# Merging weight loads and coarsening stores in a two-layer attention and expert kernel

## What was changed

Three places change. The input is loaded in 16 DMAs of half a row group each, where it was 8. The output is stored in 16 DMAs of four chunks each, where it was 32 of two. The two expert weights of a routed pair are loaded by one DMA into both halves of `wr_b`, where each half had its own; the shared pair is loaded as before.

```diff
@@ load_x_fp32
         for g in range(G):
-            P.add("gpsimd", lambda e, g=g: e.dma_start(
-                out=self.xs[:, g, :], in_=ap[g * 128:(g + 1) * 128, :]),
-                writes=tuple(self.xs_r[g]), dma=True)
+            for ch in range(0, NCH, 4):
+                P.add("gpsimd", lambda e, g=g, ch=ch: e.dma_start(
+                    out=self.xs[:, g, ch * TC:(ch + 4) * TC],
+                    in_=ap[g * 128:(g + 1) * 128, ch * TC:(ch + 4) * TC]),
+                    writes=tuple(self.xs_r[g][ch:ch + 4]), dma=True)
@@ store_out_fp32
-        for ch in range(0, NCH, 2):
+        for ch in range(0, NCH, 4):
             for g in range(G):
                 P.add("gpsimd", lambda e, g=g, ch=ch: e.dma_start(
-                    out=ap[g * 128:(g + 1) * 128, ch * TC:(ch + 2) * TC],
-                    in_=self.xs[:, g, ch * TC:(ch + 2) * TC]),
-                    reads=tuple(self.xs_r[g][ch:ch + 2]), dma=True)
+                    out=ap[g * 128:(g + 1) * 128, ch * TC:(ch + 4) * TC],
+                    in_=self.xs[:, g, ch * TC:(ch + 4) * TC]),
+                    reads=tuple(self.xs_r[g][ch:ch + 4]), dma=True)
@@ phase_moe
         for p in range(9):
             shared = (p == 8)
-            for i, eidx in enumerate((2 * p, 2 * p + 1) if not shared else (0, 1)):
-                src = wrap[eidx] if not shared else wsap[eidx]
-                self.load_w(src, wr_b[:, i, :, :], wr_rs[i], G, 1024,
-                            scale=None if not shared else 0.5)
+            if not shared:
+                pair = wrap[2 * p:2 * p + 2].rearrange("i (kg p) m -> p i kg m", p=128)
+                P.add("gpsimd", lambda e, pair=pair: e.dma_start(out=wr_b[:], in_=pair),
+                      writes=(wr_rs[0], wr_rs[1]), dma=True)
+            else:
+                for i in range(2):
+                    self.load_w(wsap[i], wr_b[:, i, :, :], wr_rs[i], G, 1024, scale=0.5)
```

## The computation

```python
# L0_ffn, 16 routed experts (top 2 gates), 2 shared ones; all experts are multiplied by their gate
xe = jnp.einsum('bsd,eod->bseo', u, Wr) + br
routed = jnp.einsum('bse,bseo->bso', g_topk, xe)
shared = (jnp.einsum('bsd,eod->bso', u, Ws) + jnp.sum(bs, axis=0)) / N_s
return u + routed + shared
...
# layer 0
xn = _layernorm(x, axis=-1)
x = x + _L0_attn_ref(xn, ...) + _L0_ffn_ref(xn, ...)
# layer 1
xn = _layernorm(x, axis=-1)
x = x + _L1_attn_ref(xn, ...) + _L1_ffn_ref(xn, ...)
return x
```

## The kernel as it stood

| what | value |
|---|---|
| time, median of 2 runs | 7330.52 us (7314.09 to 7346.95) |
| profiled execution, its own time | 7315.98 us |
| its span, slowest core | 7314.4 us |
| spans of the 8 cores | 7280.2 to 7314.4 us |
| TensorE matmuls, busy | 5346.8 us (73%) |
| VectorE, busy | 2219.0 us (30%) |
| ScalarE, busy | 2243.8 us (31%) |
| chain that ended last, expert matmuls (line 708) | 30% of the span |
| loads of routed expert weights | 16 of 2048 KB each, 16.0 us to landing |
| stores of the output | 32 of 512 KB each, 6.9 us to landing |
| loads of the input | 8 of 1024 KB each, 31.1 us to landing |

### Profiler output for the unedited kernel

One profiled execution on the slowest core, in us unless ns is written; L12 is line 12 of the kernel. 1 busy time (PEld: TensorE's weight loads), 2 busy tenths in 40 slices (PEclk: granted clock), 3 DMA queues, 4 the chain that ended last, 5 costly groups with the idle time before them and its releaser, 6 DMA issues.

```text
span 7314.4 us, 65052 instructions; the slowest of 8 cores (7280.2 to 7314.4 us)
## 1 busy us (share of the span) xinstructions
PE 5346.8 (73%) x20280; PEld 2020.3 (28%) x20280; DVE 2219.0 (30%) x3840; ACT 2243.8 (31%) x3457; POOL 129.9 (2%) x175
## 2 busy tenths in 40 slices
PE   3576458888888888885955477777777777777776
PEld 0122123333333333332412122222222222222222
DVE  5443443333333333331367510202020202020201
ACT  1232200000000000000010266565656575656565
POOL 0000000000000000002000000000000000000000
PEclk9887678888888888887966688878788888888888
DMA  5000100010110101101001000000000000000201
GB/s 75 0 1 1 25 1 11 13 24 1 24 23 2 24 1 24 24 1 45 1 6 41 0 12 9 3 9 4 9 4 0 12 1 12 1 12 1 58 1 46
DMA packets 72596, 101.92 MB, mean 14 GB/s; under 512 B 8756, under 2 KB 45620, under 8 KB 71236
## 3 DMA queue, kind: packets, MB, share of 16 engines
q0 software_dynamic: 55936, 80.81, 6.7%
q1 hardware_dynamic: 12228, 16.80, 0.7%
q10 hardware_dynamic: 4096, 0.14, 0.0%
HBM read 144.86 MB, written 16.78 MB: 22 GB/s over the span
## 4 chain that ended last, share of the span: by engine, by line
PE 60%; ACT 14%; DVE 12%; issue 6%; ACTq 3%; DMA 2%; DVEq 2%; POOLq 0%; POOL 0%; SPq 0%
PE pbH L708 30%; ACT sexp L1019 6%; PE pbH L1009 6%; PE pbH L1026 4%; PE pbH L910 3%; PE pbH L989 3%; DVE su L696 3%; ACTq L144 3%; PE pbH L965 2%; PE pbH L929 2%; DVEq L144 2%; PE pbH L520 2%; PE pbH L791 2%; PE pbH L1042 1%; ACT rbrow L985 1%
## 5 line engine op out<-in xcount | busy, mean ns | idle before, releaser
L708 PE MATMUL pbH<-su,wr_b 128*128 128x512 bf16 x8192 | 1961.4, 406 | 308.4 <-DVE su L696 308.4
L708 PEld LDWEIGHTS pbH<-su,wr_b 128*128 128x128 bf16 x8192 | 839.7, 103 | 1418.5 <-issue 580.1
L1019 ACT ACTIVATE sexp<-pbH 128x1024 bf16<-128x1024 f32 x1024 | 1011.7, 1022 | 273.5 <-PE pbH L1026 243.7
L423 ACT ACTIVATE lnsq<-xs 128x512 bf16<-128x512 bf16 x128 | 80.3, 627 | 2952.1 <-DVEq L111 2728.5
L1009 PE MATMUL pbH<-qaug,kaug 65*128 65x512 bf16 x2048 | 735.3, 453 | 233.8 <-ACT sexp L1019 232.7
L720 DVE TENSOR_TENSOR xs<-xs,pbH 128x512 bf16<-128x512 bf16 x512 | 352.0, 688 | 1423.8 <-PE pbH L708 1423.8
L1026 PE MATMUL pbH<-sexp,vaug 128*65 128x512 bf16 x2048 | 682.5, 417 | 43.8 <-ACT sexp L1019 43.8
L996 DVE TENSOR_TENSOR ohb<-pbH,rbs 64x512 bf16<-64x512 f32 x128 | 87.5, 684 | 1772.2 <-ACT rbs L993 1768.4
L696 DVE TENSOR_TENSOR su<-xn,gbs 128x512 bf16<-128x512 bf16 x1024 | 429.4, 424 | 69.7 <-issue 3.0
L1009 PEld LDWEIGHTS pbH<-qaug,kaug 65*128 65x128 bf16 x2048 | 164.4, 106 | 753.8 <-issue 752.7
L989 PE MATMUL pbH<-rbrow,ones_row_f 1*64 1x512 f32 x256 | 194.6, 850 | 199.7 <-ACT rbrow L985 199.7
(11 more groups left out here) (167 smaller groups left out, 4050.3 us busy)
## 6 DMA issues: line engine op xcount, KB each, us to landing
wr_b<-WrT POOLq DMA_DIRECT2D x16, 2048.0 KB, 16.0
out<-xs POOLq DMA_DIRECT2D x32, 512.0 KB, 6.9
xs<-xT POOLq DMA_DIRECT2D x8, 1024.0 KB, 31.1
stg<-WsT SPq DMA_DIRECT2D x64, 128.0 KB, 2.2
wfstg<-wfT SPq DMA_DIRECT2D x16, 512.0 KB, 3.9
wqk_b<-wqkv POOLq DMA_DIRECT2D x16, 512.0 KB, 5.7
wv_b<-wqkv POOLq DMA_DIRECT2D x8, 512.0 KB, 7.5
wo_b<-wout POOLq DMA_DIRECT2D x8, 512.0 KB, 5.3
```

The costliest lines, as they stand in the source:

```text
L708: e.matmul(out=self.pb[ob][:], lhsT=wr_b[:, i, kg, ob * 128:(ob + 1) * 128], rhs=rd(kg, cs), start=(first and kg == 0), stop=(last and kg ...
L1019: P.add("scalar", lambda e, s=s, bb=bb: e.activation(out=sexp[:, s, :], in_=self.pbH[bb // 2][:, 0:1024], func=AF.Exp), reads=(self.pb_r[b ...
```

## On the chip

Run time went up by 2.2%.

The changed kernel took 7469.85 us (median of 11 runs, 7453.37 to 7582.52), the kernel before 7317.73 us beside it (median of 10 runs, 7287.29 to 7434.42). The ratio, taken here and in the experiments over the runs in which neither half of the chip ran at a lowered clock (so it is not exactly the quotient of the two medians), is 1.0217, with a 95% interval of 1.0183 to 1.0251: 2.2% slower, about 159 us (0.0217 x 7317.73).

What follows compares the result with a forecast made beforehand. The prediction took the expert loop, three tenths of the span, to be bound by TensorE, each pair switch a race of weight loads and matmuls. +156, +10 and -3 sum to +163 us on 7330.52, about 7493 us, range 7435 to 7530.

Steps and rivals of the forecast that it cites:

- +156 us in the expert stage: Expert loop: TensorE waits 22.3 us for the merged weight load at each of seven switches of expert pair.
- +10 us at the end: Kernel end: stores wait for the last four chunks; 8.4 MB start near 7297.8, need about 25 us, ending near 7324.
- -3 us at the start: Input: finer loads let the first normalization start its last row group half a load earlier, -3 us.
- The late release and the joint wait: Pair switch: the merged load overwrites both halves, goes out only at 2780.99 after the last matmul, lands at about 2809.5.
- The load's duration: Merged weight load: 28.5 us, from the two loads issued together at 844, the second taking 28.2 us.
- a load by itself lands in 15.1 to 16.0 us: Pair switch before the change: first load there by 2783.2, second by 2797, wanted at about 2802; neither waited for.
- The way to another end: Rival, pair switches: merged load drains in about 24 us, seven waits of 18 us, about 7462 us; within 2%: chance 0.29.
- What a switch costs: Expert pair switch: TensorE waits 22.3 us for the merged load, at seven switches.
- TensorE's clock would add nothing: Pair switches: TensorE leaves idle time at its lower clock either way, already idling about 5 us each; nothing added.
- The removed issues: GpSimd: the removed issues, 0.87 us each, are on no path.

## Review

### Why the prediction was right

**The main cause.** Merging the two weight loads of an expert pair put each weight load behind the last matmul of the pair before, where before it ran beside matmuls. TensorE waits for it at the seven switches of routed pairs, 196.3 us in all on the slowest core (28.0 us each), where it had idled 4.8 us at each of these places. Nearly the whole slowdown of 159 us lies there: the expert stage grew by 155.3 us, from 2421.8 to 2577.1 us, and with the merged load as the only change the ratio to the kernel before was 1.0195 (1.0139 to 1.0251), against 1.0217 with all three changes.

**The total, forecast +163 us and 7493 us.** The forecast added +156 us in the expert stage, +10 us at the end and -3 us at the start. The profiled executions show +155.3, +7.3 and -2.3 us, 160.3 us together. The measured 7469.85 us is 23 us below the forecast time, 13 us of it because the kernel before took 7317.73 us beside it and not the 7330.52 us that the forecast started from. So the mechanism was right, and so were its terms. The forecast gave a chance of 0.70 to slower by over 2%; the ratio lies on that side, but its interval does not settle it.

**The late release and the joint wait.** The forecast was that the merged load can go out only after the last matmul, because it overwrites both halves of the weights and there is no second buffer. The trace after shows that: one issue, at the place of the second of the two before. The forecast took two losses as one figure, and the runs tell them apart. With two loads, both held back until the last matmul but each waited for on its own, the expert stage was 66.6 us longer than before, 9.5 us per switch. With the same two loads both waited for it was 156.5 us longer, 22.4 us per switch, the same as with the merged load. So the late release costs about two fifths and the all-or-nothing landing three fifths.

**The load's duration, forecast 28.5 us.** On the slowest core it measured 28.3 to 30.5 us, median 29.2; the medians of the eight cores lie between 27.0 and 29.4 us. The forecast took it from the first pair of the kernel before, whose two loads were issued together and needed 28.2 us; that was the right row, since the size and the DMA engines' share (0.97 there, 0.95 in the waits after) are the same. The forecast also said that a load by itself lands in 15.1 to 16.0 us. These are the least and the median of its row; the longest on that core, leaving out the first pair, took 17.7 us. Nothing hangs on it, since the second half is wanted about 23 us after its issue. The run with half the bytes shows the same rate: 15.9 us for 2048 KB of bf16 against 29.2 us for 4096 KB, so 13.3 us for 2048 KB more. As fp32 in HBM that is 4.19 MB, or 315 GB/s.

The Trainium skill, "DMA: Bandwidth & Descriptors", section "Anatomy of one DMA — SWDGE (gpsimd) path", gives about 2.0 us plus the bytes at 436 GB/s; for 8.39 MB that makes an estimate of 21.2 us, and this trace does not agree, with 29.2 us. The Trainium skill, "HBM Reference", section "Specifications (TRN2)", gives about 425 GB/s to a core that streams alone and about 358 GB/s to a core when both cores of a pair are streaming; the latter, with the same 2.0 us, makes an estimate of 25.4 us. It is nearer, and still less than the measured 29.2 us of this load, which casts fp32 to bf16 while the other cores load too. What makes up the rest is not shown.

**The way to another end, a load of 24 us.** The strongest rival of the forecast had been that the merged load, with no second request beside it, would drain in 24 us, and the time would be about 7462 us. In the changed kernel no load at a switch took less than 26.4 us on any core, so it did not come about; the measured 7469.85 us alone would not have told the two apart. But the load's own bytes do not fix its duration: with two loads issued together at each switch and each waited for on its own, the second landed 28.0 us after its issue at the first switch of core 0 and 24.2 us at the sixth (lines in the last section). The forecast, which used one duration for all seven switches, had no term for this, and in the changed kernel it needed none.

**What a switch costs, forecast 22.3 us.** It measured 22.2 us (155.3 / 7). The idle time at a switch grew by 22.4 us (medians of the eight cores, 4.8 to 27.2 us). The forecast said that TensorE's clock would add nothing, since it is at its lower level after the idle time either way; the granted clock in the wait was 0.54 before and is 0.51 now. That held nearly: the 128 matmuls after the wait took 29.9 us, where they took 30.5 us before (means over all cores and switches), 4 to 5 us less over the seven switches.

**Stores and input loads, forecast +10 and -3 us.** The part behind the routed experts grew by 7.3 us in the changed kernel and by 10.3 us with the stores and input loads changed alone. That kernel measured a ratio of 1.002, whose interval (0.9983 to 1.0057) includes 1, so the times do not settle such small terms. The stages of the profiled executions do better, although cores differ by up to 26 us in one of them (in the changed kernel the expert matmuls began at 965.4 to 991.1 us). The two kernels with the new stores and input loads have 3903.0 and 3906.0 us behind the experts and start the expert matmuls at 966.6 and 967.0 us; in the kernel before and the four variants that keep the old ones these medians are 3892.0 to 3895.7 us and 968.6 to 969.4 us. The forecast is in line with both, and why the input loads give their 2 us was not traced.

**The request itself saves nothing.** The removed issues took 0.87 us each on an engine that is 2% busy. Moving the same bytes in one request is no faster than in two issued together: TensorE's seven waits for both halves add up to 188.4 to 207.3 us on the eight cores with the merged load as the only change, and to 188.0 to 196.3 us with two requests released and waited for as the merged one. The Trainium skill, "DMA: Bandwidth & Descriptors", section "Bandwidth", advises batches of 1 MiB or more. The loads here were beyond that size before the change, and these runs show no gain from merging them further.

### What to carry to other kernels

Before merging loads into a tile that has no second buffer, ask for each part when its last reader is done and when its first reader needs it: a merged load takes the latest of the first and gives the latest landing to all. Here the two halves were released 14 us apart and needed about 17 us apart, which is what let two loads of 16 us each hide. To price a merge, look in the trace for a place where the same requests already go out together; their last landing time is close to that of the merged one (here 28.2 us against 29.2).

### What the runs showed of the hardware that was not expected

**The clock after an idle time.** Read at one switch, TensorE's clock seems to come back sooner after the longer idle time. In the kernel before, core 0, with 4.78 us of idle, the first 14 us of matmuls had a granted clock of 0.79 and held 52 matmuls; in the kernel after, core 5, with 27.87 us of idle at the same switch, 0.88 and 58 matmuls (first and second line; columns as in the windows of the kernel before):

```profile
2787.24:2801.24 14.00, 14.00 (x52) 5.74 (x53) 3.16 (x8) 0.00 (x0) 0.00 (x0) 0.79 0.64 108
...
2896.90:2910.90 14.00, 14.00 (x58) 6.01 (x59) 0.00 (x0) 0.00 (x0) 0.00 (x0) 0.88 0.01 1
```

Other switches show that a longer idle time does not in itself bring the clock back sooner. In the kernel after, core 5, 28.59 us of idle were followed by 0.90 (first line) and 29.27 us by 0.81 (second line). In the kernel before, core 5, two idle times of 4.77 and 4.78 us were followed by 0.91 and 0.81 (third and fourth line):

```profile
1289.79:1303.79 14.00, 14.00 (x59) 6.05 (x60) 0.00 (x0) 0.00 (x0) 0.00 (x0) 0.90 0.00 1
1611.30:1625.30 14.00, 14.00 (x53) 5.79 (x54) 0.00 (x0) 0.00 (x0) 0.00 (x0) 0.81 0.00 0
...
1567.95:1581.95 14.00, 14.00 (x59) 6.08 (x60) 3.16 (x8) 0.00 (x0) 0.00 (x0) 0.91 0.78 118
2759.81:2773.81 14.00, 14.00 (x53) 5.78 (x54) 3.17 (x8) 0.00 (x0) 0.00 (x0) 0.81 0.72 108
```

In these five cases the granted clock over the first us of matmuls is 0.50, the lower of its two levels (1.2 of 2.4 GHz). When it comes back varies from switch to switch, after a short and after a long wait, and a difference read at one switch is no rule. The mean over all cores and switches, for the first 14 us, moved only from 0.81 to 0.85. What sets the moment was not tried.

**Two loads issued together.** They drained one after the other, not side by side: with both released at the switch and each waited for on its own, the matmuls that need the first resumed after 16.4 us, about as long as a load takes alone (15.9 us), and no load of that core took longer than 30.1 us to land. In the same run the loads became faster as the kernel went on. These are the two loads of the first and of the sixth switch, core 0 (time to landing of the first, mean of the two, and of the second):

```profile
L678 POOL DMA_DIRECT2D wr_b<-WrT x2: 873/877/881, 1262.4 to 1263.2; - x2
DMA to landing us min/median/max: 16.5/22.2/28.0
...
L678 POOL DMA_DIRECT2D wr_b<-WrT x2: 873/877/881, 2801.8 to 2802.7; - x2
DMA to landing us min/median/max: 13.4/18.8/24.2
```

Between these switches the issues of core 0 moved from 1.6 us to 11.9 us ahead of those of core 1, each counted from its own core's start. That cores which load at the same time slow each other would fit; no run tried it.
